# Two passes of edge messages: tally products ahead of the message wait, sums by halves, and destination ids loaded at the front of the step

**Profiler page.** One profiled execution on the slowest core, in us unless ns is written; L12 is line 12 of the kernel. 1 busy time (PEld: TensorE's weight loads), 2 busy tenths in 40 slices (PEclk: granted clock), 3 DMA queues, 4 the chain that ended last, 5 costly groups with the idle time before them and its releaser, 6 DMA issues.

```text
span 2491.1 us, 49611 instructions
## 1 busy us (share of the span) xinstructions
PE 2223.8 (89%) x15066; PEld 1727.0 (69%) x15066; DVE 1524.0 (61%) x4032; ACT 470.5 (19%) x1057; POOL 1747.1 (70%) x1765
## 2 busy tenths in 40 slices
PE   2799999999999997899999999999998769999996
PEld 2576666666666666666666666666666669999995
DVE  2766666666666663465555555555554378777785
ACT  1211111111111111211111111111111133222322
POOL 2577777777777776377777777777777557777673
PEclk8899999999999995699999999999999579999998
DMA  5333333333333343333333333333333221111111
GB/s 125 81 100 99 100 99 100 99 100 99 100 100 100 99 99 97 87 81 99 100 98 99 99 95 98 98 98 99 100 98 92 66 64 50 50 50 50 46 49 50
DMA packets 156484, 218.67 MB, mean 88 GB/s; under 512 B 74232, under 2 KB 107887, under 8 KB 156276
## 3 DMA queue, kind: packets, MB, share of 16 engines
q0 software_dynamic: 56000, 114.80, 18.4%
q1 hardware_dynamic: 93236, 98.88, 14.7%
q10 hardware_dynamic: 7168, 4.09, 0.6%
HBM read 207.48 MB, written 10.12 MB: 87 GB/s over the span
## 4 chain that ended last, share of the span: by engine, by line
POOL 44%; issue 30%; PE 18%; DVE 3%; DMA 3%; POOLq 0%; ACT 0%; SPq 0%; DVEq 0%; ACTq 0%
POOL gat L523 44%; PE ps L708 6%; PE ps L699 6%; PE ps L593 3%; DMA gat<-dst_row 1%; PE ps L782 1%; DMA cbase_dram<-cint 1%; DMA gat<-z_dram,idx 1%; PE ps L778 1%; PE ps L651 1%; PE ps L611 1%; DVE node_a L1191 1%; DVE node_b L1097 0%; PE ps L627 0%; DVE node_b L1171 0%
## 5 line engine op out<-in xcount | busy, mean ns | idle before, releaser
L523 POOL DMA_INDIRECT gat<-p_dram,idx x1422 | 1418.2, 997 | 508.0 <-issue 450.3
L651 PE MATMUL ps<-node_a,x 128*128 128x512 bf16 x2400 | 739.6, 391 | 14.0 <-DVE node_a L1191 14.0
L593 PE MATMUL ps<-hot,msg 128*128 128x64 f32 x3232 | 425.4, 288 | 76.5 <-ACT msg L887 52.8
L1191 DVE TENSOR_SCALAR node_a<-ps,row_id 128x512 bf16<-128x512 f16 x1200 | 484.6, 467 | 8.4 <-PE ps L651 7.2
L593 PEld LDWEIGHTS ps<-hot,msg 128*128 128x128 f32 x3232 | 399.3, 201 | 97.8 <-ACT msg L887 63.0
L651 PE MATMUL ps<-node_a,adj 128*128 128x512 bf16 x1200 | 467.0, 389 | 0.0
L1153 DVE TENSOR_SCALAR lhs<-dbc,base_p 64x1024 f32<-64x1024 int32 x202 | 155.2, 768 | 477.2 <-DMA dbc<-dst_row 477.2
L583 PEld LDWEIGHTS ps<-rhs,lhs 96*128 96x128 f32 x3232 | 411.2, 200 | 44.1 <-DVE lhs L1153 15.6
L523 POOL DMA_INDIRECT gat<-z_dram,idx x328 | 318.9, 972 | 161.1 <-issue 98.4
L583 PE MATMUL ps<-rhs,lhs 96*128 96x128 f32 x3232 | 415.4, 284 | 14.6 <-DVE lhs L1153 10.8
L651 PEld LDWEIGHTS ps<-node_a,x 128*128 128x128 bf16 x2400 | 241.4, 104 | 269.0 <-issue 28.5
(11 more groups left out here) (146 smaller groups left out, 1650.2 us busy)
## 6 DMA issues: line engine op xcount, KB each, us to landing
dbc<-dst_row SPq DMA_DIRECT2D x202, 256.0 KB
lhs<-eaT SPq DMA_DIRECT2D x202, 128.0 KB
gat<-p_dram,idx POOLq DMA_INDIRECT x1422
rhs<-q_dram SPq DMA_DIRECT2D x202, 32.0 KB
gat<-z_dram,idx POOLq DMA_INDIRECT x328
idx<-src_g SPq DMA_DIRECT2D x243, 4.0 KB
p_dram<-node_a ACTq DMA_DIRECT2D x12, 256.0 KB, 3.4
q_dram<-node_b SPq DMA_DIRECT2D x12, 256.0 KB, 3.3
```

Of the source, the lines that this page charges most:

```text
L523: return pool.indirect_dma_start(out=out_, out_offset=None, in_=table, in_offset=bass.IndirectOffsetOnAxis(ap=index, axis=0))
L593: last = nc.tensor.matmul(ps_agg(s), (msg if p < 2 else gat)[s][:, c, :], hot[s][:, c, (0 if p < 2 else 1), :], start=(c == 0), stop=(c == ...
L651: mm = nc.tensor.matmul(ps_own, p_part[k][:, t, :], shot[j % 2][:, t - t0, :, :].rearrange("p j e -> p (j e)"), start=(t == 0 and k == 0), ...
L1191: last = V.tensor_scalar(shot[j % 2][:, t - t0, :, :].rearrange("p j e -> p (j e)"), ps_ids, row_id[:, t:t + 1], None, ALU.is_equal)
```

**Old kernel.**

| | us |
|---|---|
| median of three runs | 2493.58 |
| the profiled execution's own time | 2492.94 |
| its span, first to last instruction | 2491.1 |
| PE busy (share of the span) | 2223.8 (89%) |
| POOL busy | 1747.1 (70%) |
| DVE (VectorE) busy | 1524.0 (61%) |
| ACT (ScalarE) busy | 470.5 (19%) |
| L523, all 1422 gathers from `p_dram` | 1418.2, 508.0 idle before them |
| mean granted TensorE clock | 0.929 of full speed |

**Computes.**

```
# network 0: two message steps
h = x
for _ in range(2):
    edge_input = concat([h[src], h[dst], edge_attr])          # 128 + 128 + 32
    m_ij = relu(edge_input @ We1 + be1) @ We2 + be2
    h = h + segment_sum(m_ij, dst)
x = layernorm(x + h + bias0)
# network 1: graph convolution
norm = dinv[src] * ew * dinv[dst]      # deg = segment_sum(edge weights, dst)
x = layernorm(x + relu(segment_sum((x @ W1.T)[src] * norm, dst) + bias1) + x)
```

**Patch.** In SP's `load` the wait for L1153 of two groups before and the load of `dbc` move from behind the load of `idx` to the front of the step, ahead of the wait for the gathers of two groups before. On TensorE `sums` no longer waits for both halves of the relu ahead of everything. It waits for the window's add and the one-hots, does the tally products (pass 0), waits for the first half of the relu, does the products of chunks 0 to 3, waits for the second half, and does those of chunks 4 to 7. The number of products is the same; a step has one more wait.

```diff
@@ load, SP @@
                         old = p > 0 or not first
                         if old:
+                            sp.wait_ge(oht_made, nth(p, g) - 1)
+                        row = dst_row[bass.ds(g * GE, GE)].rearrange("(a n) -> a n", a=1)
+                        sp.dma_start(dbc[s][:, :], row.to_broadcast([W, GE])).then_inc(dbc_in[s], 16)
+                        if old:
                             if first:
                                 sp.wait_ge(rows_in[s][1], 16 * p * TAILS[s])
                             else:
...
                         if not first:
                             sp.dma_start(idx[s][:, :], src_g[bass.ds(g, 1), :, :].rearrange("a p k -> (a p) k")
                                          ).then_inc(idx_in[s], 16)
-                        if old:
-                            sp.wait_ge(oht_made, nth(p, g) - 1)
-                        row = dst_row[bass.ds(g * GE, GE)].rearrange("(a n) -> a n", a=1)
-                        sp.dma_start(dbc[s][:, :], row.to_broadcast([W, GE])).then_inc(dbc_in[s], 16)
@@ TensorE @@
+            def tally_products(s):
                 for c in range(CH):
+                    nc.tensor.matmul(ps_cw(s), tally[s][:, c, :], hot_bf(s)[:, c, :],
+                                     start=(c == 0), stop=(c == CH - 1))
+
+            def sum_products(p, s, c0, c1):
+                for c in range(c0, c1):
                     last = nc.tensor.matmul(ps_agg(s), (msg if p < 2 else gat)[s][:, c, :],
                                             hot[s][:, c, (0 if p < 2 else 1), :], start=(c == 0), stop=(c == CH - 1))
                 return last
@@ sums, TensorE @@
                         n = nth(p, g)
-                        pe.wait_ge(relu_done, 2 * n + 2)
+                        if again(p, g):
+                            pe.wait_ge(agg_added, n - 1)
                         if p == 0:
                             pe.wait_ge(hotw_made, g + 1)
+                            tally_products(s)
                         else:
                             pe.wait_ge(hot_made, n + 1)
-                        if again(p, g):
-                            pe.wait_ge(agg_added, n - 1)
-                        scatter_products(p, s).then_inc(scat_mm, 1)
+                        pe.wait_ge(relu_done, 2 * n + 1)
+                        sum_products(p, s, 0, HALF)
+                        pe.wait_ge(relu_done, 2 * n + 2)
+                        sum_products(p, s, HALF, CH).then_inc(scat_mm, 1)
```

More of the change, by code:

```diff
@@ L595, in scatter_products @@
                 return last
+            def scatter_products(p, s):
+                if p == 0:
+                    tally_products(s)
+                return sum_products(p, s, 0, CH)
             for p in range(3):
```

**Forecast.** POOL's gather issue was taken to bound the loops of passes 0 and 1. Gains of 15 + 10 + 4.2 = 29.2 us from 2492.94 gave 2463.7, or 2464.5 for the median of runs, range 2447 to 2492.

**Effect.** Faster: a run takes 1.0% less time than it did.

| | us |
|---|---|
| changed kernel, median of 5 runs | 2467.31 (2457.81 to 2471.58) |
| kernel before, median of 5 runs | 2491.92 (2489.06 to 2494.75) |
| ratio | 0.9898, 95% interval 0.9882 to 0.9915 |
| profiled execution, its span | 2464.42, 2462.6 |

In the changed file the lines have moved: L1153 of before is L1162, L1047 is L1056, L1212 is L1221, L593 is L594, and L523 is the same.

The account below looks back on a forecast made before the run.

Parts of the forecast that it names:

- The bound: Gather loops of passes 0 and 1: they run at POOL's pace, 1.25 us per undisturbed gather, with 60 us of stretch together.
- The load of `dbc`, the distance: With dbc loaded early, L1153 starts at a fixed distance behind L1047: 1.23 us in pass 0, 0.60 in pass 1.
- Pass 0: Gather loop of pass 0: L1153 costs 3 us instead of 18, 15 gained; ends 18 gained and 10 lost.
- Pass 1: Gather loop of pass 1: L1153 costs 7 us instead of 17.6, 10 gained; ends 15 gained and 10 lost.
- L1047's bad place: Pass 1: start of L1047 at which it holds POOL's gather, in 38 of 97 steps before the change.
- D: Pass 1: L1047 starts 0.05 to 0.1 later, leaves its bad place, most of its 17 us go; 2450; 13%.
- E: Passes 0 and 1: L1047 enters its bad place as the landing comes 0.15 earlier; 31 us slower, 2524; 10%.
- The ends: Ends of passes 0 and 1: tally products and first half of the sums run before the last landing; 4.2 us together.
- The sum: Whole kernel: 15 + 10 + 4.2 = 29.2 us off 2492.94, giving 2463.7; 2464.5 for the median of runs.
- The law of the first place: POOL's gathers: stretch is the VectorE instruction's end minus gather start minus 0.11, if that instruction began before the gather.
- Rival B: Gather loops: L1047, L1051, L1052, L1153 form a gapless run holding POOL to its end; 53 us slower, 2546.5; 9%.
- Rival C: Gather loops: stretch only moves, the 60 us stay within 5 and only the ends of passes gain; 2489; 18%.

Follow-up runs that it names:

- the kernel with the three memsets: Changed kernel with three one-element memsets, each waited for, ahead of every L1153 in both passes; 2500.5 us, ratio 1.0043 to the kernel before.
- the ids-alone kernel: Kernel before with only the dbc load moved to the front of SP's step; 2467.34 us, ratio 0.9915 to the kernel before.

**Why the prediction was right.**

*The bound.* POOL's rate in the gather loops was the bound before and is after. The split of the sums by itself left the loop of pass 0 as it was (892.3 and 892.9 us) and moved that of pass 1 by no more than profiles of the same loop differ by; a delay in a VectorE with idle time moved that loop by 26 us.

*The load of `dbc`, the distance.* Forecast 1.23 and 0.60 behind L1047; measured 1.23 and 0.61 in the median. The wait is gone in both passes.

*Pass 0: 15 us forecast, 11.4 found.* The term that was mis-sized is what L1153 still costs: 3 forecast, 6.6 found. In three steps of four it costs 0.01 or less, the lower end of the forecast; what stretch their gathers have beside it is the cast's, as in the row of 503.78, and was paid before too. Every fourth step is 0.35 later and costs 0.24 in the mean, 6 us in all. The prediction named that case ("if the loop's branches and registers put it 0.3 later ... costs 0.29") and took it as an end of the range for all steps, where it is the value of a quarter of them. The loop turns round once in four groups, which stands in the code.

*Pass 1: 10 forecast, 11.0 found.* L1153 goes from 17.6 to 6.2, where 7 was forecast. L1047's bad place was entered as often as before (37 of 97 steps, 38 before), so rivals D and E did not come about.

*The ends: 4.2 forecast, 3.9 found* (2.26 and 1.68); the products 1.99 us instead of 1.81, more than half of the 3.62 of sixteen.

*The sum.* The three terms found make 26.3 of the 29.2 forecast; the medians of the runs differ by 24.6. The 28.5 between the two profiled spans holds 1.5 of an earlier start and 0.5 behind pass 1 that the change did not make, and a single profile's loop of pass 1 can be 5 us off. So the mechanism was right, but how close the total came is in part luck.

*The law of the first place is not complete.* The prediction has it hold "if that instruction began before the gather". Beginning a little before isn't enough: in the kernel with the three memsets, L1057 starts at 1501.17, 0.03 ahead of the gather of 1501.20, and that gather takes 0.94 us, while L1057 itself takes 0.76 instead of 0.69. In pass 1 L1047 starts so near this edge (0.02 ahead in the median) that a few hundredths decide whether a step pays half a microsecond or nothing.

*Rival B*, a gapless run that holds POOL to its end, did not happen in the steps: the gather of 503.78 under L1061 and L1162 is 0.98, where B made 1.63. What it was drawn from is still there: the gather of 1033.13, beside `table_parts` of pass 1, is 8.62 us in the changed kernel.

Why POOL loses there and wins against L1061 followed by L1162 isn't settled. In pass 0 the same instructions of `table_parts` make no such gather (the longest beside them is 1.43 us), and why wasn't found either.

*Rival C*, the stretch only moves: it went from 58 us to 36, so no. The later experiments show how near it was: half a microsecond of delay gives it all back.

What makes the run-to-run width of 14 us isn't settled. Two parts show in the profiles: the ids-alone kernel moves the same load as the changed one, and its pass 1 was 5 us shorter, with L1047 in its bad place in 28 steps instead of 37; and pass 2 varies by 7.6 us. That is read from profiles, not tested.

**What to carry to other kernels.**

Where an engine that issues work is the bound, its row in the groups by line shows by its mean (982 ns against an undisturbed 945) that something holds it, although no wait is listed; find which instructions of the other engine lie beside the long ones, and at which offset. An idle engine is then not free to start when it likes: a fixed distance that falls well is worth more than an early start, and its value is to be read from the measured offsets before a delay is added. The fix is cheap and fragile; measure the distance that an added instruction really makes (0.27 and 0.16 us here for the same memset and wait in two places), since a guess of it turned a forecast gain into a loss.

**What the runs showed of the hardware.**

- A gather issue of 0.945 us is held at two places in these profiles. At its start it is held by the two-input f32 tensor_tensor, the cast and the int32 tensor_scalar, up to their end less 0.11 (0.48 us in the row of 1502.17, 0.035 in that of 503.78, 0.325 in that of 1505.89); at about 0.8 by the tensor_scalar, up to its end less 0.81 (0.345 us in the row of 530.07). The tensor_tensor does not hold it there: L1057 lies across that place in the gather of 1504.64, which takes 0.94. The cast wasn't seen there. The law read before the change gave 0.51 for a gather of another kernel that measured 0.495.
- The hold at the start has an edge. Over the eleven profiles of this study, an L1047 that starts 0.06 to 0.2 us ahead of a gather lengthened it in all of 223 cases, one that starts 0.04 or less ahead in 9 of 177; there L1047 itself takes 0.74 us in the mean instead of 0.69.
- Read the other way, VectorE is held by POOL: the same L1153 is 0.74 us long and, in the changed kernel, up to 0.98 where it starts about 0.5 into a gather.
- The Trainium skill ("SBUF — State Buffer", "Who interferes with whom") infers that tensor_tensor does not hold descriptor generation, as it takes only the pair's read interface. The profiles disagree: in the kernel before, the gather of 1502.17 is 0.48 us longer with L1047 ahead of it and no other VectorE instruction beside it, and moving L1047 by 0.27, with L1153 behind it, took the gathers longer by over 0.4 us from 31 to 8 in pass 1.
